# Distances of the alignment handled batch by batch, and shorter last router products

## What was changed

Moments, deviation, normalisation, products and square root are now taken batch by batch. The squares of x's norm are no longer summed by TensorE from a squared copy, but computed from the variance on VectorE (`bb`) and added by two products with the identity. The way through DRAM is gone: `DS` is set to the large number, and eight transfers per batch, each of 120 pieces of 128 B into one partition, move the distances there directly, three issued by SyncE and five by GpSimd. The scan waits for all 64 before its first slot. Loads of weights are issued behind them, and `KZ` is zeroed behind GpSimd's issues. For the last batch the router's products and the ranking stream only the columns that are read, 8 instead of 128 and 24 instead of 120.

```diff
                 sp.dma_start(X[:, 2 * b:2 * b + 2, :],
                              A["x"][b].rearrange("(u p) d -> p u d", p=P)).then_inc(s_x[b], 16)
                 sp.dma_start(C[:, b, :], A["ctx_1024"][b]).then_inc(s_x[b], 16)
+            sp.wait_ge(s_cst, 1)
+            sp.dma_start(rcost[:, PADR - 1, 0:CW], bigt[0:B, 0:CW]).then_inc(s_fill, 16)
+            sp.wait_ge(s_ds, 1)
+            for b in range(B):
+                sp.wait_ge(s_dist, b + 1)
+                for c in range(NC - SW, NC):
+                    lane = LANES * b + NC - 1 - c
+                    sp.dma_start(DS[lane:lane + 1, c:c + T1, :], dd[:, b, c * CW:(c + 1) * CW]).then_inc(s_dst, 16)
...
-                sp.dma_start(dsk.rearrange("t p k -> t (p k)")[:, i * 1024:(i + 1) * 1024], bigt[:, :]).then_inc(s_fill, 16)
-            sp.dma_start(rcost[:, PADR - 1, 0:CW], bigt[0:B, 0:CW]).then_inc(s_fill, 16)
-            sp.wait_ge(s_fill, 80)
-            sp.wait_ge(s_dist, 1)
-            for b in range(B):
-                dst = bass.AP(dsk.tensor, b * LANES * CW + (NC - 1) * CW,
-                              [[P * CW, T1], [(P - 1) * CW, NC], [1, CW]])
-                sp.dma_start(dst, dd[:, b, :].rearrange("i (c k) -> i c k", c=NC)).then_inc(s_dst, 16)
-            sp.wait_ge(s_dst, 128)
-            for i in range(4):
-                n = SLOTS // 4
-                sp.dma_start(DS[:, i * n:(i + 1) * n, :],
-                             dsk[i * n:(i + 1) * n].rearrange("t p k -> p t k")).then_inc(s_dld[i], 16)
...
-            pool.memset(KZ[:, :, :, :].bitcast(fp32), 0.0)
             pool.memset(eps5[:, :], 1e-5)
+            pool.wait_ge(s_pool, 1)
+            pool.affine_select(out=ident[:, :], in_=ident[:, :], compare_op=ALU.not_equal, fill=1.0,
+                               base=0, pattern=[[-1, P]], channel_multiplier=1).then_inc(s_cst, 1)
+            pool.memset(DS[:, :, :], BIG).then_inc(s_ds, 1)
             pool.iota(iota0[:, :], pattern=[[1, S]], base=0, channel_multiplier=0,
                       allow_small_or_imprecise_dtypes=True)
             pool.iota(iotah[:, :], pattern=[[2, S]], base=1, channel_multiplier=0,
...
                                pattern=[[-1, P]], channel_multiplier=1).then_inc(s_cst, 2)
+            pool.wait_ge(s_ds, 1)
+            for b in range(B):
+                pool.wait_ge(s_dist, b + 1)
+                for c in range(NC - SW):
+                    lane = LANES * b + NC - 1 - c
+                    pool.dma_start(DS[lane:lane + 1, c:c + T1, :], dd[:, b, c * CW:(c + 1) * CW]).then_inc(s_dsp, 16)
...
             act.wait_ge(s_cst, 2)
-            act.wait_ge(s_var, 1)
-            act.activation(sd[:, :], mv[:, :, 1], ACT.Sqrt, bias=eps5[:, :]).then_inc(s_sd, 1)
+
+            def deviation(b):
+                act.wait_ge(s_var, b + 1)
+                act.activation(sd[:, 2 * b:2 * b + 2], mv[:, 2 * b:2 * b + 2, 1], ACT.Sqrt, bias=eps5[:, :]).then_inc(s_sd, 1)
+
+            def distance(b):
+                act.wait_ge(s_d2, b + 1)
+                act.activation(dd[:, b, :], dd[:, b, :], ACT.Sqrt).then_inc(s_dist, 1)
+
+            deviation(0)
             for b in range(B):
                 q = b % 2
...
                 if b >= 2:
                     act.wait_ge(s_d2p, b - 1)
-                act.activation(lnT[:, q], flat(pT[q]), ACT.Copy)
-                act.activation(sqT[:, q], flat(pT[q]), ACT.Square).then_inc(s_lnT, 1)
-            act.wait_ge(s_d2, B)
-            act.activation(dd[:, :, :], dd[:, :, :], ACT.Sqrt).then_inc(s_dist, 1)
+                act.activation(lnT[:, q], flat(pT[q]), ACT.Copy).then_inc(s_lnT, 1)
+                if b >= 2:
+                    distance(b - 2)
+            distance(B - 2)
+            distance(B - 1)
             for k in range(NSB):
                 act.wait_ge(s_slot, SB * (k + 1))
                 for b in range(1, B, 2):
...
                 pe.wait_ge(s_cT, b + 1)
+                pe.wait_ge(s_bb, b + 1)
                 if b >= 2:
                     pe.wait_ge(s_d2, b - 1)
                 o = pD[q][0:T1, 0, :]
                 for c in range(2):
                     pe.matmul(o, cT2[:, q, c * T1:(c + 1) * T1], lnT[:, q, c * S:(c + 1) * S], start=(c == 0), stop=False)
-                    last = pe.matmul(o, ones[:, 0:T1], sqT[:, q, c * S:(c + 1) * S], start=False, stop=(c == 1))
+                for u in range(2):
+                    last = pe.matmul(o[:, u * P:(u + 1) * P], bb[:, 2 * b + u:2 * b + u + 1].to_broadcast([P, T1]), ident[:, :],
+                                     start=False, stop=(u == 1))
                 last.then_inc(s_d2p, 1)
 
             for b in range(B):
...
                 pe.wait_ge(s_x[b], 32)
                 if b >= 2:
                     pe.wait_ge(s_lnT, b - 1)
                     pe.wait_ge(s_cT, b - 1)
                 for c in range(2):
+                    last = pe.transpose(pC[q][:, c, 0:T1], C[:, b, c * P:(c + 1) * P], ident[0:T1, 0:T1])
+                last.then_inc(s_cp, 1)
+                pe.wait_ge(s_ln, 2 * b + 2)
+                for c in range(2):
                     for u in range(2):
-                        pe.transpose(pT[q][:, c, u * P:(u + 1) * P], LN[:, b % 2, u, c * P:(c + 1) * P], ident[:, :])
-                for c in range(2):
-                    last = pe.transpose(pC[q][:, c, 0:T1], C[:, b, c * P:(c + 1) * P], ident[0:T1, 0:T1])
+                        last = pe.transpose(pT[q][:, c, u * P:(u + 1) * P], LN[:, b % 2, u, c * P:(c + 1) * P], ident[:, :])
                 last.then_inc(s_lnp, 1)
                 if b:
...
-                            last = pe.matmul(m[:, 0, u * P:(u + 1) * P], hT[:, c, u * P:(u + 1) * P], wide(wr[:, c, :]),
+                            w, n = (wide(wr[:, c, :]), P) if b < B - 1 else (wr[:, c, :], NE)
+                            last = pe.matmul(m[:, 0, u * P:u * P + n], hT[:, c, u * P:(u + 1) * P], w,
                                              start=(c == 0), stop=(c == 1))
...
-                    copies = P // ((n + 1) * NE)
+                    copies = P // ((n + 1) * NE) if b < B - 1 else 1
...
-            for b in range(B):
+            def moments(b):
                 dve.wait_ge(s_x[b], 32)
                 for u in (2 * b, 2 * b + 1):
                     last = dve.bn_stats(st[:, u, :], X[:, u, :])
-            link(last)
-            for u in range(NT):
-                last = dve.bn_aggr(mv[:, u, :], st[:, u, :])
-            last.then_inc(s_var, 1)
-            dve.wait_ge(s_sd, 1)
-            link(dve.reciprocal(rs[:, :], sd[:, :]))
+                link(last)
+                for u in (2 * b, 2 * b + 1):
+                    last = dve.bn_aggr(mv[:, u, :], st[:, u, :])
+                last.then_inc(s_var, 1)
+
+            def d2(b):
+                q = b % 2
+                dve.wait_ge(s_d2p, b + 1)
+                dve.wait_ge(s_aa, b + 1)
+                dve.tensor_scalar(dd[:, b, :], pD[q][0:T1, 0, :], aa[:, b:b + 1], 0.0, ALU.add, ALU.max).then_inc(s_d2, 1)
+
+            moments(0)
+            for b in range(B):
+                q, two = b % 2, slice(2 * b, 2 * b + 2)
+                if b + 1 < B:
+                    moments(b + 1)
+                dve.wait_ge(s_cp, b + 1)
+                if b >= 2:
+                    dve.wait_ge(s_d2p, b - 1)
+                dve.tensor_scalar(cT2[:, q].rearrange("p (c i) -> p c i", c=2), pC[q][:, :, 0:T1], -2.0, None, ALU.mult).then_inc(s_cT, 1)
+                dve.wait_ge(s_sd, b + 1)
+                link(dve.reciprocal(rs[:, two], sd[:, two]))
+                if b >= 2:
+                    dve.wait_ge(s_lnp, b - 1)
+                for u in (2 * b, 2 * b + 1):
+                    dve.tensor_scalar(LN[:, b % 2, u % 2, :], X[:, u, :], mv[:, u, 0:1], rs[:, u:u + 1],
+                                      ALU.subtract, ALU.mult).then_inc(s_ln, 1)
+                link(dve.tensor_tensor(bw[:, two], mv[:, two, 1], rs[:, two], ALU.mult))
+                dve.scalar_tensor_tensor(bb[:, two], bw[:, two], float(D), rs[:, two], ALU.mult, ALU.mult).then_inc(s_bb, 1)
+                if b >= 2:
+                    d2(b - 2)
+            d2(B - 2)
+            d2(B - 1)
             dve.wait_ge(s_cst, 2)
             cells = ident[0:PS, 0:PS].rearrange("p (s b) -> p s b", b=B)
             dve.tensor_reduce(inseg[:, :], cells, AX, ALU.add)
             dve.tensor_reduce(inrow[:, :], ident[0:PS, 0:PS].rearrange("p (s b) -> p b s", b=B), AX, ALU.add)
             dve.tensor_copy(rowin[:, :, :], ident[0:B, 0:B].unsqueeze(1).to_broadcast([B, NSEG, B]))
 
...
             dve.wait_ge(s_corner, 16)
...
             for t in range(SLOTS):
-                if t % (SLOTS // 4) == 0:
-                    dve.wait_ge(s_dld[t // (SLOTS // 4)], 16)
+                if t == 0:
+                    dve.wait_ge(s_dst, 16 * B * SW)
+                    dve.wait_ge(s_dsp, 16 * B * (NC - SW))
```

More of the change, by code:

```diff
@@ L26 @@
 OFF = 1024.0
+SW = 3
 FAR = 8192.0
@@ L53, in xattn_moe_kernel @@
```

(62 more changed lines are left out.)

## The computation

```python
# per batch b of 8: LN(x[b]) is 256 x 256, ctx[b] is 120 x 256
D = sqrt(max(|ctx_i|^2 + |LN(x)_j|^2 - 2 ctx_i . LN(x)_j, 0))   # 120 x 256 distances
R[i, j] = D[i, j] + min(R[i-1, j], R[i, j-1], R[i-1, j-1])      # cumulative cost
(i_idx, j_idx, valid) = backtrack(R)                             # cheapest path
x = x + zeros(256, 256).at[j_idx].add(ctx[i_idx] * valid)
# then: layer norm, rope, grouped attention with residual, rms norm,
logits = h @ router_w + router_b       # 8 experts, the two largest are taken
out = x + sum of weight_e * (W3_e (silu(W1_e h + b1_e) * (W2_e h + b2_e)) + b3_e)
```

## Where the time went without the edit

| what | before |
|---|---|
| time, median of 3 runs | 947.19 us (943.9 to 947.59) |
| the profiled execution's own time | 948.97 us |
| span of the profiled execution | 947.2 us |
| granted TensorE clock, mean | 0.864 |
| PE busy | 642.6 us (68%) |
| DVE (VectorE) busy | 535.4 us (57%) |
| ACT (ScalarE) busy | 341.4 us (36%) |
| POOL (GpSimd) busy | 334.5 us (35%) |

### One profiled run, no edit

The page is one execution under the profiler, slowest core; times in us unless marked ns, Lnnn a source line. Parts: engine busy times, 40 slices in busy tenths (PEclk is TensorE's granted clock), DMA queues, the critical chain, the costliest instruction groups (busy, mean ns, idle before and its releaser), DMA issues. The chain is left out here.

```text
span 947.2 us, 16072 instructions
## 1 busy us (share of the span) xinstructions
PE 642.6 (68%) x5046; PEld 578.1 (61%) x5046; DVE 535.4 (57%) x1767; ACT 341.4 (36%) x1113; POOL 334.5 (35%) x390
## 2 busy tenths in 40 slices
PE   0710000052788888887875299799999799999994
PEld 0510000031576667666764299799999799999994
DVE  4328887983767676767765235445544444444542
ACT  1310000001466776767764133233333233333331
POOL 4000000006823143333032428846747822325431
PEclk9965555575779999989999599899999899999998
DMA  8153110003710010010011366969397951221221
GB/s 230 42 88 63 29 30 15 14 0 133 222 46 13 12 37 22 12 46 12 12 46 46 108 181 188 289 138 283 76 259 211 275 120 22 35 32 30 67 31 17
DMA packets 84235, 83.68 MB, mean 88 GB/s; under 512 B 43368, under 2 KB 72272, under 8 KB 84048
## 3 DMA queue, kind: packets, MB, share of 16 engines
q0 software_dynamic: 26880, 60.11, 22.8%
q1 hardware_dynamic: 52432, 21.26, 9.8%
q10 hardware_dynamic: 4864, 1.60, 0.7%
HBM read 64.51 MB, written 18.38 MB: 88 GB/s over the span
## 5 line engine op out<-in xcount | busy, mean ns | idle before, releaser
L1054 PE MATMUL bank<-KZ,wsplit 128*128 128x256 f32 x1920 | 255.3, 287 | 15.3 <-POOL wsplit L578 13.8
L1054 PEld LDWEIGHTS bank<-KZ,wsplit 128*128 128x128 f32 x1920 | 242.7, 194 | 17.2 <-issue 17.2
L1428 DVE SCALAR_TENSOR_TENSOR bank<-bank,b2T,X 128x256 f32<-128x256 f32 x160 | 78.9, 493 | 190.1 <-ACT X L826 190.1
L826 ACT ACTIVATE X<-bank,b1T 128x256 f32<-128x256 f32 x160 | 75.8, 474 | 254.7 <-PE bank L1054 252.8
L1069 PE MATMUL bank<-wsplit,QT 128*128 128x256 f32 x960 | 140.8, 286 | 8.2 <-DVE QT L1413 6.0
L1069 PEld LDWEIGHTS bank<-wsplit,QT 128*128 128x128 f32 x960 | 123.5, 188 | 16.9 <-DVE QT L1413 10.1
L993 PE MATMUL bank<-ident,attention 128*128 128x128 f32 x384 | 69.7, 293 | 38.2 <-ACT attention L789 19.8
L867 PE MATMUL bank<-CE,rowin 8*120 8x15 f32 x2 | 0.6, 366 | 136.6 <-DVE align L1164 136.6
L558 POOL DMA_DIRECT2D raw<-in_W x24 | 19.7, 820 | 202.6 <-DVE r L1212 196.4
L982 PE MATMUL bank<-KZ,QT 128*128 128x128 f32 (+1 forms) x256 | 82.6, 347 | 4.7 <-ACT KZ L748 4.7
L867 PEld LDWEIGHTS bank<-CE,rowin 8*120 8x120 f32 x2 | 0.5, 293 | 137.0 <-DVE align L1164 137.0
(11 more groups left out here) (228 smaller groups left out, 1162.3 us busy)
## 6 DMA issues: line engine op xcount, KB each, us to landing
raw<-in_W POOLq DMA_DIRECT2D x24, 1024.0 KB, 6.6
wsplit<-in_W POOLq DMA_DIRECT2D x24, 1024.0 KB, 9.3
X<-expert_rows SPq DMA_DIRECT2D x21, 256.0 KB, 2.7
expert_rows<-padrow SPq DMA_DIRECT2D x8, 260.0 KB, 2.5
X<-in_x SPq DMA_DIRECT2D x8, 256.0 KB, 4.9
dist_skewed<-align SPq DMA_DIRECT2D x4, 512.0 KB
align<-dist_skewed SPq DMA_DIRECT2D x4, 512.0 KB, 6.8
out<-X SPq DMA_DIRECT2D x8, 256.0 KB, 2.1
```

Of the source, the lines that this page charges most:

```text
L826: act.activation(silu[:, f % 2, :], HB[f % 3][:, 0, :], ACT.Silu, bias=b1T[:, e, f:f + 1]).then_inc(s_silu, 1)
L1054: last = pe.matmul(HB[f % 3][:, j, :], w[:, c, o], x[:, c, :], start=(c == 0 and k == 0), stop=(c == 1 and k == 2))
L1428: dve.scalar_tensor_tensor(HB[f % 3][:, 0, :], HB[f % 3][:, 1, :], b2T[:, e, f:f + 1], silu[:, f % 2, :], ALU.add, ALU.mult).then_inc(s_hb, 1)
```

## On the chip

The edit saved 1.6% of the run time.

| what | after |
|---|---|
| time, median of 4 runs | 934.44 us (929.94 to 935.85); the kernel before beside it 947.39 us |
| ratio to before | 0.9839, 95% interval 0.9801 to 0.9877 |
| the profiled execution's own time | 934.81 us |
| span of the profiled execution | 933.1 us |
| granted TensorE clock, mean | 0.866 |

A forecast was written before the change was run, and what follows sets the result against it. The prediction took the chain ahead of the alignment scan to bound the kernel: 947.2 us less 13 for the earlier scan and 1.5 for the router gives 932.7 us. It forecast 932.5 us, range 925 to 943 us.

The forecast's parts named there:

- The chain ahead of the scan bounds the kernel: Work before the alignment scan, which starts at 68.30 us: nothing later can begin until then, so its loss is the kernel's.
- First batch from about 7.5 us: Normalisation ahead of the scan: batch 0 starts about 11 us earlier, 4.1 us a batch kept, last distances at about 43 us.
- Of the trip only the last batch's part stays: Distances' transfer from square root to scan, 12.93 us before: only the last batch's share remains ahead of the scan.
- The first case: GpSimd's 40 transfers at 0.82 us an issue: ends near 47 us, scan starts at about 52 us, 16 us earlier.
- The 13 us that the forecast took: Gain at the scan's start, taken between 16 us (0.82 us an issue) and 8 us (1.0 us an issue).
- The rival: GpSimd's 40 issues cost 1.62 us each, 65 us; scan starts near 85 us, kernel about 962 us; slower 0.10.
- The router term of 1.5 us: Last router product and following ranking, on attention's serial tail: 8 or 24 columns may give 1.5 us.
- Zeroing and the rest behind the issues hide under the scan: GpSimd's queue: the zeroing moved behind the transfer issues hides under the scan; no size given.
- the scan's term: Gain from the scan starting earlier, taken as 13 us.
- the sum of 14.5 us: Whole forecast gain: 13 us from the scan's earlier start and 1.5 us from router product and ranking.

## Review

### Why the prediction was right, and where a term was off

The forecast was 932.5 us within 925 to 943 us; measured were 934.44 us against 947.39 us, 0.9839 of before.

The main cause is the order by batches. Statistics, normalisation, products and square root of one batch no longer wait for the statistics of all, so the last distance is ready at 41.00 us instead of 55.37 us, and the scan, which nothing later can bypass, starts at 51.52 us instead of 68.30 us. With this order kept and the old way through DRAM put back, the kernel took 930.92 us, which cannot be told from the changed kernel's time. With the direct transfers put alone into the kernel before, it took 961.65 us, 14 us more than before. No run separated the early statistics from the new way to take the norm of x, but the trace does so in part: of the 16.78 us, 10.46 us are there when the first batch is normalised, at a point that the new norm cannot have touched.

- **The chain ahead of the scan bounds the kernel, and what it loses the kernel loses.** Right, within a few us: the lead of 16.8 us at the scan's start is 16.4 us when the experts begin. In the kernel of before with the direct transfers alone, the scan started 12.4 us later than before (80.69 us), and the time grew by 14.5 us (by 11.7 us between the two profiled executions).
- **First batch from about 7.5 us, 4.1 us a batch, last distances near 43 us.** Close: the first normalisation started at 8.51 us, and the last distances came at 41.00 us. The seven steps between normalisations average 3.92 us, but they are of two kinds. After a first one of 2.93 us come two of 5.42 and 5.03 us, in which VectorE waited 2.96 and 2.17 us for TensorE, and then four of 3.51 to 3.54 us. In the first 20 us four transposes take TensorE 1.12 us, from 22.70 us on 0.66 us. The granted clock reads 1.00 (2.4 GHz) in both stretches, so it does not show this difference, and its cause stays open. In another run of the same first stage, with only the router's products put back to full width, the transposes are fast from 17.45 us on, and the scan starts at 49.61 us.
- **Of the trip only the last batch's part stays; GpSimd issues at 0.82 us and ends near 47 us, the scan starts at 52 us, or at 60 us with 1.0 us an issue; 13 us taken.** The first case came true, GpSimd ended at 46.62 us and the scan started at 51.52 us, but by luck: two errors cancelled. GpSimd needs only 0.53 us an issue, so that five take 2.7 us. But the roots of the last three batches ended at 38.36, 39.70 and 41.00 us, 1.3 us apart, so that the issues of all three, 15 of them in 7.97 us, were still to do and ended 5.6 us behind the last root. At 0.82 us they would have taken 12.3 us, and GpSimd would have ended near 51 us (an estimate from these rows). The 13 us that the forecast took, between 16 and 8 us, were 3.8 us short of the 16.78 us. The Trainium skill says, in DMA: Bandwidth & Descriptors, section Rules for kernel authors, that spreading transfers over issuing engines gives no bandwidth and "only saves sequencer issue time". On the issue time the runs agree: with all 64 issued by SyncE the scan started at 78.45 us and the kernel took 960.83 us. The bandwidth was not tested here.
- **The rival, issues as dear as indirect ones at 1.62 us.** It fell: 0.55 us at most.
- **The router term of 1.5 us.** This step was wrong. It took the time of the products for column time. Eight weight loads take 1.78 us whether 128 or 8 columns follow them, and the products went from 2.05 to 1.85 us. With the full width put back, product and ranking took 6.78 us from start to end instead of 6.43 us: the term was worth 0.35 us, and the total of 932.2 us cannot be told from that of the changed kernel.
- **Zeroing and the rest behind the issues hide under the scan.** The zeroing cost nothing, though it ran ahead of the scan, at 46.61 to 50.14 us, while VectorE waited for the transfers. A step was overlooked: the rope tables' products on GpSimd also moved and fell into the scan. Four of VectorE's steps there took 0.59 to 0.73 us instead of 0.19 or 0.28 us, and the scan lost 1.4 us. In the one run where these products moved but ended before the scan started, no step was slow and the scan took 79.2 us, against 80.8 us here and 79.4 us before; in three others they met the scan at other times, and each time four steps were slow. In SBUF — State Buffer, section Who interferes with whom, the Trainium skill says that a VectorE instruction with two SBUF inputs contends with a GpSimd instruction that reads SBUF. The traces agree: the slow steps are such ones, and the shuffle between them, with one input, stays at 0.15 us.

So the scan's term was too small by 3.8 us and the router's too large by 1.15 us; 1.4 us went to the slow scan steps. The total fell by 13.0 us (14.1 us between the profiled executions), where the lead at the experts was 16.4 us. In the profile the expert stage takes 2.3 us of that back; it took 406.9 to 409.2 us over all six profiles without any change to it, and why is open. That the sum of 14.5 us came so near is thus in part luck, as a gain that was put too low stood against losses that were not in the forecast.

### What to carry to other kernels

Where one long serial stage waits for all batches, first make the work ahead of it flow batch by batch; the route of a transfer matters then only for the part that is left when the last batch is ready, and should be priced by issues per engine: 64 small ones on one queue cost 56 us here. Where a matmul takes as long as its weight load, as the router's did here, cutting its columns saves next to nothing. When issues move to the front of a queue, look at what is pushed back behind them, and at what that will meet.

### What the runs showed that was not expected

GpSimd issued a transfer of 120 pieces of 128 B in 0.53 us, SyncE in 0.81 us and one every 0.87 us, though GpSimd's large weight transfers show 0.82 us. The profile lists GpSimd's transfers as software_dynamic and SyncE's as hardware_dynamic. The Trainium skill calls hardware-generated descriptors the ones with the faster setup (DMA: Bandwidth & Descriptors, section SWDGE vs HWDGE vs iDMA); for the time in which the issuing engine is held, the measurement here says the opposite for this shape, and it decides.

From the root of the last batch to the first scan step the direct route took 10.52 us with 64 transfers, the one through DRAM 6.90 us with one store left and a quarter of the load. So the direct transfers, which the change brought in, are no part of the gain. The way through DRAM did this although, in its run, GpSimd zeroed a tile beside VectorE's normalisation of the second batch, which took 3.58 instead of 0.73 us for it; with that zeroing behind the distances its scan might start some 2 us earlier still (an estimate from the 2.15 us by which its last root was later, 43.15 against 41.00 us; no run shows it).
